# Who copies the transposed tiles out of PSUM: VectorE and ScalarE in turn, or VectorE alone

## The edit

VectorE copies all 32 blocks of a tile, where it copied the even ones; ScalarE's copies of the odd blocks and their semaphore go away. TensorE waits on VectorE's semaphore alone.

```diff
@@ scalar engine
                                              bias=stats[:, 12 + j:13 + j],
                                              scale=1.0 / D).then_inc(ac_ln, 1)
-                                for ic in range(1, NC, 2):
-                                    tg = tr_base(u, p) + j * 32 + ic
-                                    s.wait_ge(p2_tr, tg + 1)
-                                    s.copy(
-                                        hT[:, ic * 512 + j * 128:
-                                           ic * 512 + j * 128 + 128],
-                                        trp[tg % 4][:],
-                                    ).then_inc(p2_trva, 1)
@@ tensor engine
                                     if tg >= 4:
-                                        t.wait_ge(p2_trv, (tg - 3 + 1) // 2)
-                                        t.wait_ge(p2_trva, (tg - 3) // 2)
+                                        t.wait_ge(p2_trv, tg - 3)
                                     t.transpose(trp[tg % 4][:],
...
                                 if oc == 0:
-                                    t.wait_ge(p2_trv, (tr_base(u, p) + 128) // 2)
-                                    t.wait_ge(p2_trva, (tr_base(u, p) + 128) // 2)
+                                    t.wait_ge(p2_trv, tr_base(u, p) + 128)
@@ vector engine
-                                for ic in range(0, NC, 2):
+                                for ic in range(NC):
                                     tg = tr_base(u, p) + j * 32 + ic
                                     v.wait_ge(p2_tr, tg + 1)
                                     v.tensor_copy(
```

More of the change, by code:

```diff
@@ L134, in build_nc @@
     p2_trv = sem1("p2_trv")
-    p2_trva = sem1("p2_trva")
     p2_pe = sem1("p2_pe")
```

## The program it belongs to

```python
# x: (1, 8192, 4096) float32
def ffn(x, qweight, scales, scaled_zeros, bias):
    w = (qweight.astype(float32) * scales + scaled_zeros).reshape(4096, 4096)
    return einsum('bsi,oi->bso', x, w) + bias

def attn(x, w1, w2, b2, sparse_mask):
    a = einsum('ds,td->st', w1, w2) * sparse_mask
    return gelu(einsum('bds,st->bdt', x, a) + b2)

x = x + 0.5 * ffn(layernorm(x), ...)
x = x + attn(layernorm(x), ...)
x = x + 0.5 * ffn(layernorm(x), ...)
```

## Baseline

| what | value |
|---|---|
| median of 2 runs | 3462.21 us (3440.23 to 3484.2) |
| profiled execution, its own time | 3474.46 us |
| its span on core 3, the slowest | 3472.9 us |
| spans of the 8 cores | 3414.2 to 3472.9 us |
| TensorE matmul busy | 2096.8 us, 60% |
| VectorE busy | 882.8 us, 25% |
| ScalarE busy | 268.6 us, 8% |
| copies `hT<-tr` on ScalarE | 384, 266 ns each |
| copies `hT<-tr` on VectorE | 384, 224 ns each |
| TensorE transposes into `tr` | 768, 265 ns each |
| sums of squares on ScalarE | 24, 3618 ns each |

### Its profile

One profiled execution on the slowest core, in us unless ns is written; L12 is line 12 of the kernel. 1 busy time (PEld: TensorE's weight loads), 2 busy tenths in 40 slices (PEclk: granted clock), 3 DMA queues, 4 the chain that ended last, 5 costly groups with the idle time before them and its releaser, 6 DMA issues.

```text
span 3472.9 us, 31624 instructions; the slowest of 8 cores (3414.2 to 3472.9 us)
## 1 busy us (share of the span) xinstructions
PE 2096.8 (60%) x9304; PEld 948.8 (27%) x9304; DVE 882.8 (25%) x4035; ACT 268.6 (8%) x541; POOL 83.6 (2%) x144
## 2 busy tenths in 40 slices
PE   1333335631775066918289957599925998566996
PEld 0112222210332033403033322233302343222332
DVE  1223331440774156600210032300002001322000
ACT  0000000000000000000310032400014000322000
POOL 0000000000000000000000000000000000000000
PEclk9999999765877577859589967589856998676988
DMA  9888885798989969882614301333371432040433
GB/s 143 124 135 135 149 144 145 159 185 141 151 158 186 174 118 175 189 174 97 194 49 146 106 11 64 97 97 97 97 254 37 128 115 69 23 138 11 135 114 129
DMA packets 506799, 433.46 MB, mean 125 GB/s; under 512 B 268432, under 2 KB 470960, under 8 KB 496400
## 3 DMA queue, kind: packets, MB, share of 16 engines
q1 hardware_dynamic: 214480, 255.34, 25.1%
q0 software_dynamic: 28992, 108.98, 20.7%
q10 hardware_dynamic: 263168, 67.11, 10.2%
HBM read 441.02 MB, written 91.10 MB: 153 GB/s over the span
## 4 chain that ended last, share of the span: by engine, by line
PE 52%; DMA 18%; another core or an unknown queue 12%; DVE 8%; ACT 4%; issue 4%; DVEq 0%; SPq 0%; ACTq 0%; POOLq 0%
PE ps L558 31%; DMA w2bT<-w2t 11%; PE pa L378 10%; PE tr L533 5%; DMA wdqT<-asm 3%; ACT sq_scr L488 3%; DVE x_sb L638 2%; PE ptr L363 2%; DMA w2t<-w2bT 2%; DVE asm L319 2%; DVE h_tmp L613 2%; DMA x_sb<-x_in 2%; PE ps L568 1%; DVE w2t L279 1%
## 5 line engine op out<-in xcount | busy, mean ns | idle before, releaser
L558 PE MATMUL ps<-mv,hT 128*128 128x512 bf16 x4536 | 1092.3, 407 | 141.8 <-DVE x_sb L638 136.8
L558 PEld LDWEIGHTS ps<-mv,hT 128*128 128x128 bf16 x4536 | 465.3, 103 | 767.0 <-issue 303.8
L378 PE MATMUL pa<-w2t,w1blk 128*128 128x512 bf16 x1760 | 445.3, 419 | 320.0 <-DMA w1blk<-w 267.4
L353 PE MATMUL ptr<-ident_bf,qt 128*128 128x128 bf16 x1024 | 175.0, 264 | 366.6 <-DMA qt<-w 201.2
L533 PE MATMUL tr<-ident_bf,h_tmp 128*128 128x128 bf16 x768 | 182.2, 265 | 337.2 <-DVE h_tmp L613 333.5
L378 PEld LDWEIGHTS pa<-w2t,w1blk 128*128 128x128 bf16 x1760 | 183.6, 106 | 568.5 <-issue 402.9
L638 DVE SCALAR_TENSOR_TENSOR x_sb<-ps,x_sb 128x512 f32<-128x512 f32 x128 | 80.8, 687 | 1003.5 <-PE ps L568 1003.5
L363 PE MATMUL ptr<-ident_bf,wout 128*128 128x128 bf16 x1024 | 164.2, 237 | 183.8 <-DVE asm L319 175.1
L279 DVE COPY w2t<-ptr 128x128 bf16<-128x128 bf16 x1024 | 164.9, 218 | 375.5 <-DMA w2bT<-w2t 282.2
L294 DVE TENSOR_SCALAR wout<-qt,scl_sb,zro_sb 128x128 bf16<-128x128 bf16 x1024 | 231.2, 305 | 0.4 <-issue 0.3
L353 PEld LDWEIGHTS ptr<-ident_bf,qt 128*128 128x128 bf16 x1024 | 106.8, 104 | 434.6 <-issue 409.1
(11 more groups left out here) (35 smaller groups left out, 262.6 us busy)
## 6 DMA issues: line engine op xcount, KB each, us to landing
mv<-wdqT SPq DMA_DIRECT2D x64, 2048.0 KB, 15.7
w2t<-w2bT SPq DMA_DIRECT2D x14, 4096.0 KB, 49.6
w1blk<-w POOLq DMA_DIRECT2D x16, 2048.0 KB, 53.3
qt<-w POOLq DMA_DIRECT2D x32, 1024.0 KB, 14.1
w2bT<-w2t ACTq DMA_DIRECT2D x32, 1024.0 KB, 22.8
qt<-qw POOLq DMA_DIRECT2D x32, 1024.0 KB, 14.6
wdqT<-asm ACTq DMA_DIRECT2D x32, 1024.0 KB, 19.4
x_sb<-x_in SPq DMA_DIRECT2D x8, 2048.0 KB, 19.2
```

Source lines behind the costliest of these rows:

```text
L353: t.transpose(ptr[b % 4][:], qt[:, (r % 2) * D + blk * 128: (r % 2) * D + blk * 128 + 128], ident_bf[:]).then_inc(w2tr, 1)
L378: ins = t.matmul(pa[k % 2][:], w1blk[:, dc * 1024 + st * 128: dc * 1024 + st * 128 + 128], w2t[:, (qq % 2) * NC * 512 + dc * 512: (qq % 2) ...
L558: t.matmul(psb[j][:], hT[:, ic * 512 + j * 128: ic * 512 + j * 128 + 128], mv[:, sl + ii * 512:sl + ii * 512 + 512], start=(ii == 0), stop ...
```

## Measured

Faster: a run takes 4.1% less time than it did.

The change makes the kernel faster: ratio to the kernel before 0.9588, 95% interval [0.9539, 0.9637]. The median of 11 runs is 3332.25 us (3302.86 to 3495.18), beside 3475.65 us of 10 runs for the kernel before.

A forecast was written before the change was run, and what follows sets the result against it. The prediction took normalization stages to be bound by tiles not overlapping, with VectorE and TensorE waiting behind ScalarE's copies and sums. It summed 3462 - 90 + 4 = 3376 us and predicted 3374 us, range 3338 to 3404 us.

The forecast's parts named there:

- 90 us in sum: Normalization stages: row sums overlap the previous tile's work, saving 45 us in first layers and 45 us in the others.
- The copies on VectorE: Normalization stages: 16 more copies per tile at 0.17 us each stay hidden behind TensorE, except the last, some 0.25 us.
- the reading of TensorE's pace: Transposes in normalization stages: 32 take 7.86 us, 0.25 us each, back to back, at a granted clock of 0.50.
- the base of 3462 us: Whole kernel: the time before the change, 3462 us, from which the forecast sum starts.
- The upside by a rising clock: Transposes: denser stages might raise TensorE's clock from 0.50, gaining 24 x 2 = 48 us more; no separate chance given.
- The 4 us for a lower clock in the matmuls: Matmuls after a stage: TensorE rests less and may be granted a little less than 0.95, costing 4 us.
- The way to a slower kernel: Normalization copies: VectorE alone keeps 0.46 us per copy, adding 161 us, giving 3533 us; slower by over 2%: chance 0.02.

## Afterwards

### Why the prediction had the larger cause right and the gain too small

**The main cause of the outcome is that ScalarE's row sums of the next tile no longer stand behind its copies of this tile.** With a wait that put them back there, and nothing else changed, the six normalization stages took 387.0 us in place of 292.1 us: 94.9 us. With the overlap alone (the changed kernel with a second wait per transpose) the stages took 335.9 us beside 425.4 us before: 89.5 us. The prediction had this in the same terms: three of four tiles in each stage, 7.5 us each in the first layers, which take two passes of sums, and 3.7 us in the others, which take one, 90 us in sum. That was right, and so was its claim that a row-sum pass of 3.62 us, or two, would fit behind the normalizing, transposing and copying of a tile: after the change VectorE went on to the next tile of a first layer without idle time, where it had stood idle for 7.77 us.

**The copies on VectorE were hidden, as forecast.** The price of moving 384 copies was set at one copy a tile, some 0.25 us. The changed kernel with two waits per transpose takes 186.4 us for its 24 tiles of transposes, with VectorE copying alone; the kernel before took 185.9 us with two engines copying. At that pace it makes no difference who copies. At the pace that came, the copies are hidden no longer: TensorE can start a block every 0.133 us but takes 0.185 us a block in the tile read, because every fourth block waits until VectorE has emptied a tile of the ring, 0.74 us after that tile's transpose began, of which the copy itself is 0.22 us. Whether a longer ring would bring the rest was not tried.

**The step that failed is the reading of TensorE's pace.** The prediction said that TensorE delivers a transposed block every 0.25 us "at its granted clock of 0.50", and so left the 7.7 us for 32 transposes in place. They fell to 6.0 us, at the same granted clock of 0.50. What had paced them was TensorE's own instruction stream: it executed two wait instructions per transpose, one per copying engine, and the change, by leaving one copying engine, left one wait. With one wait a transpose can follow the other after 0.133 us, with two after 0.232 us. Two runs show it from both sides. With one wait per transpose and both engines still copying, the 24 tiles took 147.8 us and the stages fell by 40.7 us. With a second, long satisfied wait put into the changed kernel, the 24 tiles took 186.4 us in place of 144.9 us and 43.8 us of the gain were gone (335.9 - 292.1). This term, 41 us in the stages, was missing from the sum altogether. With it the sum counts 90 + 41 = 131 us for the stages, which fell by 133.3 us. For the whole time it would have given 3462 - 90 - 41 + 4 = 3335 us; that this is so near the 3332.25 us measured is partly luck, since the base of 3462 us was a median of two runs and ten runs gave 3475.65 us, so that 127 us of the 143 us are accounted for.

**The evidence lay in the trace of the kernel before.** The diff takes out one of two waits in front of 768 transposes, and the prediction counted the copies and not the waits. The weight loads of the transposes came at an even 0.233 us; both copying engines waited for TensorE ahead of nearly every copy (380 and 378 of 384 each); and the wait view gave only 0.9 + 0.2 us of TensorE's idle time to the copies of VectorE and ScalarE. So TensorE set the pace. That its own stream did, and not its clock, was to be seen in the first four transposes of the part, which have no wait in front of them: they started 0.08 us apart at the same granted clock of 0.50. The first part of the same kernel pointed the same way: its transposes have one wait each, and there 32 blocks went through in 5.55 us. The prediction used that row for the speed of VectorE alone, and named the clock beside TensorE's slower pace; the clock was 0.84 around that row, so the row by itself did not decide between the two. The page Perfetto Trace Analysis of the Trainium skill, section Per-instruction lifecycle: what the profiler-reported window actually captures, warns that parts of an instruction's life lie outside its profiled window; here the matmul's own duration of 265 ns was the same at both paces, so it told nothing of the pace.

**The upside by a rising clock came near in size by luck, and for another reason.** The prediction saw 48 us more if TensorE's clock rose from 0.50 in denser stages. 41 us came, but the clock was 0.50 in the transposes of every tile, on every core, of all five kernels traced. It was the number of waits that moved the mean time of 32 transposes from 7.7 us to 6.0 us.

**The 4 us for a lower clock in the matmuls had the wrong sign.** The prediction expected TensorE, resting less, to be granted a little less clock in the matmuls. The matmul parts took 1355.1 us in sum after and 1368.5 us before, and the granted clock in them, a mean over the 8 cores, was 0.876 after and 0.862 before. The shorter time goes with the higher clock. But with the sums held back, and so with rests nearly as long as before, they took 1355.9 us at 0.874, and with one wait and both engines copying 1364.7 us at 0.866. So the length of the rests does not account for the differences, and what gave the higher clock stays open; each is one execution, and within the last one the cores alone spread from 1356.8 to 1376.3 us.

**The way to a slower kernel** was that VectorE, alone on the ring, would keep the 0.46 us from copy to copy that it had when it took every second block. It took 32 blocks in 5.82 us, 0.18 us each. The 0.46 us had been TensorE's pace for two blocks and not VectorE's.

### What to carry to other kernels

When a loop's work is handed from one engine to another and back, count the wait instructions that each engine executes per step as well as the work: on a short instruction they can be the larger part. Before two engines share a queue of small jobs, look at what else stands behind those jobs in the program order of the helper; here its help cost 95 us of waiting and brought next to nothing: the stages took 384.7 us with both engines copying and 387.0 us with VectorE alone, when each transpose had one wait and the sums came late. And where a producer's starts are evenly spaced and all its consumers wait for it, compare with the same operation elsewhere in the trace, at the same granted clock and with fewer waits in front, before the clock is blamed.

### What the runs showed of the hardware that was not expected

- A wait on a semaphore that has long had its value is not free on TensorE: with it 32 transposes took 7.55 to 7.68 us, without it 5.85 us. The records of two waits in a row start 0.106 us apart. Without a wait, four transposes started 0.08 us apart; with one wait 0.133 us, with two 0.232 us, all at a granted clock of 0.50.
- At a granted clock of 0.50, 128x128 transposes with one wait each started 0.13 us apart, in bursts of four; the ring of four PSUM tiles then held them to 0.74 us for four, the time from the start of a transpose through its copy to the next transpose into the same tile.
- ScalarE in the ring, at 265 ns a copy beside VectorE's 218 ns, cost only 147.8 beside 144.9 us for 768 blocks when each transpose had one wait.
